# Cross-attention with a mixture of experts: the last value burst moved into the next step, the small products reordered, keys spilled ahead of queries

## What was changed

`attend_values(3)` of a batch moves from behind slot 11 of its step to slot 0 of the next step, where it reads the value tile of the older batch, and the copy of its result (`ots`) moves with it to slot 1 of ScalarE. K0 moves from slot 3 to 2, ahead of Q, OT from 0 to 4, AT from 5 to 6 and V2 from 7 to 8; OT and K0 change places in the list that gives the banks. The evictions follow. The tiles of the second norm's transposes and of the logits change places between `sa[0]` and `sa[1]`. SyncE issues the upper keys, the upper queries, the lower keys and the lower queries in this order, where queries came before keys.

```diff
-    JOBS = ["xT", "OT", "Q", "K0", "K1", "AT", "V01", "V2", "MT", "WO"]
+    JOBS = ["xT", "K0", "Q", "OT", "K1", "AT", "V01", "V2", "MT", "WO"]
...
-    turned2 = sa[0][:, 0:HALVES * S]
-    logits_out = sa[1][0:S, 0:E]
+    turned2 = sa[1][:, 0:HALVES * S]
+    logits_out = sa[0][0:S, 0:E]
...
-    JOB_AT = {"xT": 0, "OT": 0, "Q": 2, "K0": 3, "K1": 4, "AT": 5, "V01": 6, "V2": 7, "MT": 9, "WO": WO_AT}
+    JOB_AT = {"xT": 0, "K0": 2, "Q": 2, "OT": 4, "K1": 4, "AT": 6, "V01": 6, "V2": 8, "MT": 9, "WO": WO_AT}
...
-                sp.wait_ge(q_hi, i + 2)
-                for r in (0, 1):
-                    sp.dma_start(spill[w, r, :, :, T:ROW], qh[:, w]).then_inc(spilled[w], 16)
-                sp.wait_ge(q_lo, i + 2)
-                sp.dma_start(spill[w, 2, :, :, T:ROW], ql[:, w]).then_inc(spilled[w], 16)
                 for k in range(HALVES):
                     sp.wait_ge(k_hi[k], i + 2)
                 for r in (0, 2):
                     sp.dma_start(spill[w, r, :, :, 0:T], kh[:, w]).then_inc(spilled[w], 16)
-                if attend:
-                    sp.wait_ge(b_scored[SLOTS // 2 - 1], i)
+                sp.wait_ge(q_hi, i + 2)
+                for r in (0, 1):
+                    sp.dma_start(spill[w, r, :, :, T:ROW], qh[:, w]).then_inc(spilled[w], 16)
                 for k in range(HALVES):
                     sp.wait_ge(k_lo[k], i + 2)
                 sp.dma_start(spill[w, 1, :, :, 0:T], kl[:, w]).then_inc(spilled[w], 16)
+                sp.wait_ge(q_lo, i + 2)
+                sp.dma_start(spill[w, 2, :, :, T:ROW], ql[:, w]).then_inc(spilled[w], 16)
+                if attend:
+                    sp.wait_ge(b_scored[SLOTS // 2 - 1], i)
                 sp.wait_ge(spilled[w], in_spill(i + 1, w))
...
# ScalarE
+                if n == 1 and output:
+                    act.wait_ge(b_pv[GROUPS - 1], i - 1)
+                    reached(act, done["OT"], i - 2)
+                    nc.scalar.copy(ots[:], ot[:, 0:GROUPS * S]).then_inc(ot_out, 1)
-                if n == 2 and project:          # qf
+                if n == 3 and project:
-                if n in (3, 4) and project:     # kh
-                    half = n - 3
+                if n in (2, 4) and project:
+                    half = n // 2 - 1
-                if n == 5 and output:           # att, upper half
+                if n == 6 and output:
-                if n == 8 and find:             # vt of V2
+                if n == 9 and find:
-                if n == SLOTS and attend:
-                    act.wait_ge(b_pv[GROUPS - 1], i)
-                    reached(act, done["OT"], i - 1)
-                    nc.scalar.copy(ots[:], ot[:, 0:GROUPS * S]).then_inc(ot_out, 1)
...
# VectorE
-                if n == 1 and output:           # rsum, at
+                if n == 4 and output:
-                if n in (3, 4) and project:     # kl
-                    half = n - 3
+                if n in (3, 5) and project:
+                    half = n // 2 - 1
-                if n == 5 and norm:             # mv, ve
+                if n == 6 and norm:
-                if n == 6 and output:           # att, lower half
+                if n == 7 and output:
...
# TensorE
                     if h < 2:
-                        reached(pe, xt2_lo if h == 0 else lg_out, i - 3 if h == 0 else i - 4)
+                        reached(pe, lg_out if h == 0 else xt2_lo, i - 4 if h == 0 else i - 3)
...
-            def attend_values(g):
+            def attend_values(g, made, v):
                 for c in range(CH):
-                    pe.wait_ge(b_exp[CH * g + c], i)
+                    pe.wait_ge(b_exp[CH * g + c], made)
...
-                if attend and n >= CH + 1 and n % CH == 1:
-                    attend_values(n // CH - 1)
+                if attend and n > CH and n < SLOTS and n % CH == 1:
+                    attend_values(n // CH - 1, i, w)
+                if output and n == 0:
+                    attend_values(GROUPS - 1, i - 1, u)
                 if find and n < 8:
                     find_max(2 * n + 1)
...
# the two waits of LG and X2 for the maxima change places with their banks: H - 3 and H - 1
```

More of the change, by code:

```diff
@@ L783, in attend_values @@
                     for j in range(HG):
-                        last = MM(ot[32 * j:32 * j + DV, g * S:(g + 1) * S], vt[:, w, c, HG * g + j, :],
+                        last = MM(ot[32 * j:32 * j + DV, g * S:(g + 1) * S], vt[:, v, c, HG * g + j, :],
                                   pt[0:KC, (CH * g + c) % RING, j * S:(j + 1) * S], start=(c == 0), stop=(c == CH - 1),
@@ L863, in step @@
                     if find:
-                        pe.wait_ge(a_top[H - 3], i + 1)
+                        pe.wait_ge(a_top[H - 1], i + 1)
                     logits(i - 4)
@@ L870, in step @@
                     if find:
-                        pe.wait_ge(a_top[H - 1], i + 1)
+                        pe.wait_ge(a_top[H - 3], i + 1)
                     for a in range(HALVES):
```

## The program it belongs to

```python
def reference(x, ctx, mask, ...):
    # 32 batches, 112 queries, 375 keys, width 256, 16 heads of 16
    q = split_heads(layernorm(x) @ Wq.T + bq)
    k = split_heads(ctx @ Wk.T + bk)
    v = split_heads(ctx @ Wv.T + bv)
    s = where(mask == 0, -1e10, q @ k.T / sqrt(16))
    x = x + (softmax(s) @ v).merge_heads() @ Wo.T + bo
    h = layernorm(x)
    # 8 experts, the top 2 of a router, width 1024, gelu
    y = sum(cw[e] * (gelu(h @ w1[e].T + b1[e]) @ w2[e].T + b2[e]) for e in top2(h @ router_w.T + router_b))
    return x + layernorm(y + h) * ln_w + ln_b
```

## Baseline

| what | value |
|---|---|
| time, median of 3 runs | 1215.72 us (1211.03 to 1217.63) |
| the profiled execution's own time | 1213.23 us |
| its span | 1211.3 us |
| TensorE matmul busy in the span | 1014.7 us (84%) |
| VectorE busy | 855.1 us (71%) |
| ScalarE busy | 549.4 us (45%) |
| 300 to 400 us of the span: TensorE, VectorE, ScalarE busy | 93.14, 79.58, 65.22 us |
| granted TensorE clock there | 1.00 |
| from one K1 to the next (400.05 to 419.25 us) | 19.20 us |
| eviction of K1 to kh on ScalarE | 0.57 us, starting at 401.21 us |
| loads of the stack, issue to landing, median | 3.2 us |

### Its profile

How to read it: one execution, slowest core, us unless ns; L and a number is a source line. 1 busy time by engine, 2 the same in 40 slices (tenths; PEclk the granted TensorE clock), 3 DMA queues, 4 the chain that set the end, 5 groups by cost and what they waited for, 6 DMA issues and landing times. The chain is left out here.

```text
span 1211.3 us, 32661 instructions
## 1 busy us (share of the span) xinstructions
PE 1014.7 (84%) x10534; PEld 798.9 (66%) x10535; DVE 855.1 (71%) x2534; ACT 549.4 (45%) x1241; POOL 431.8 (36%) x428
## 2 busy tenths in 40 slices
PE   1589999999999999999999315999999999999371
PEld 1356666666766666666766214888888888888351
DVE  5687777778777877777786694666666666666268
ACT  1256666666666666666665102333333333333143
POOL 4332323232332323233230043344444444442165
PEclk9689999999999999999999656999999999999786
DMA  9644656565555555655552422111111111120494
GB/s 214 157 140 138 174 157 169 155 172 155 166 166 161 169 148 172 165 159 166 161 149 78 172 118 86 37 52 52 43 43 52 52 43 43 52 50 30 113 252 144
DMA packets 131273, 149.17 MB, mean 123 GB/s; under 512 B 37324, under 2 KB 117016, under 8 KB 130072
## 3 DMA queue, kind: packets, MB, share of 16 engines
q1 hardware_dynamic: 123992, 130.06, 38.8%
q0 software_dynamic: 6720, 18.36, 4.9%
q10 hardware_dynamic: 512, 0.12, 0.1%
HBM read 94.03 MB, written 54.35 MB: 122 GB/s over the span
## 5 line engine op out<-in xcount | busy, mean ns | idle before, releaser
L579 DVE CUSTOM_DVE_ANT_0 sa<-sa,mask_add 112x375 f32<-112x375 f32 x512 | 270.8, 569 | 33.6 <-PE sa L755 33.2
L423 ACT ACTIVATE pt<-sb 125x448 f32<-125x448 f32 x384 | 208.8, 545 | 122.8 <-PE sb L771 95.7
L1294 ACT ACTIVATE g<-hb,b 128x256 f32<-128x256 f32 x280 | 117.3, 470 | 269.2 <-PE hb L1258 269.2
L755 PE MATMUL sa<-stack 96*112 96x375 f16 x512 | 159.7, 345 | 45.7 <-DVE top L579 23.7
L1324 DVE CAST hh<-g 128x512 f16<-128x512 f32 x140 | 69.4, 496 | 122.6 <-ACT g L1294 122.6
L1256 PE MATMUL hb<-xt,w1h 128*128 128x256 f16 x560 | 153.7, 274 | 1.7 <-DVE xt L1317 1.7
L1257 PE MATMUL hb<-xt,w1h 128*128 128x256 f16 x560 | 153.7, 274 | 0.0
L1258 PE MATMUL hb<-xt,w1l 128*128 128x256 f16 x560 | 153.6, 274 | 0.0
L1270 PE MATMUL yb<-w2h,hh 128*128 x560 | 152.6, 273 | 0.0
L1272 PE MATMUL yb<-w2h,hl 128*128 x560 | 152.6, 273 | 0.0
L1271 PE MATMUL yb<-w2l,hh 128*128 x560 | 152.6, 273 | 0.0
(11 more groups left out here) (231 smaller groups left out, 2243.7 us busy)
## 6 DMA issues: line engine op xcount, KB each, us to landing
stack<-spill SPq DMA_DIRECT2D x192, 149.8 KB, 3.2
w_in<-in_w SPq DMA_DIRECT2D x32, 512.0 KB, 4.6
ct<-in_ctxT SPq DMA_DIRECT2D x32, 375.0 KB, 3.2
spill<-kh SPq DMA_DIRECT2D x64, 187.5 KB, 3.4
w_halves<-w_out SPq DMA_DIRECT2D x32, 256.0 KB, 3.3
spill<-qh SPq DMA_DIRECT2D x64, 112.0 KB, 2.5
y<-y SPq DMA_DIRECT2D x16, 448.0 KB, 11.8
spill<-kl SPq DMA_DIRECT2D x32, 187.5 KB, 3.5
```

Of the source, the lines that this page charges most:

```text
L423: nc.scalar.activation(pt[0:KC, n % RING, :], sbk[n % NS][0:KC, 0:HG * S], ACT.Exp, scale=SCORE_SCALE).then_inc(b_exp[n], 1)
L579: V.tensor_tensor_reduce(sa[h % NA][0:S, 0:T], sa[h % NA][0:S, 0:T], mask_add[:], 1.0, -3.0e38, ALU.add, ALU.max, top[:, u, h:h + 1]).then ...
L755: MM(sa[h % NA][0:S, 0:T], stack[0:96, u, h // 2, T + q:T + q + S], stack[0:96, u, h // 2, 0:T], start=True, stop=True).then_inc(a_scored[ ...
```

## Measured

Run time went up by 5.6%.

The changed kernel takes 1282.63 us (median of 4 runs, 1281.86 to 1283.58) against 1214.18 us (4 runs): a ratio of 1.0563, 95% interval 1.053 to 1.0597. It is 5.6% slower, outside the predicted range of 1190 to 1243 us.

What follows compares the result with a forecast made beforehand. TensorE, nearly saturated, alone would allow 18.4 us a step (1192 us), but the K1-spill-reload chain, growing past its slack, holds 19.2 to 19.5: plus 0 to 9 us over 30 steps, middle 4, giving 1219 us, range 1190 to 1243.

Steps and rivals of the forecast that it cites:

- idle 0.53 us in front of the last burst: TensorE's wait for exponentials before the last value burst, 0.53 us in the step shown; the change was to remove it.
- chain named as the danger: K1, its eviction, spill, reload, next batch's first score; predicted to grow 0.9 to 1.2 us and make TensorE wait.
- likeliest case: The point forecast of 1219 us: freed TensorE time becomes a wait at the first score, 19.2 to 19.5 us a step.
- the chances: Odds given for the changed kernel's time: faster 0.36, same 0.27, slower 0.37.
- 0.8 us of slack: Before the change, reload's third part lands near 411.5 and the score at 412.28 reads it: about 0.8 us spare.
- K1 was to end 0.4 us later: With the 0.77 us burst between first score and K1, K1's end after that score moves back about 0.4 us.
- waits for maxima ahead of K1: TensorE's waits for VectorE's running maxima, 0.7 us; some might go, as K0 and K1 evictions are read one slot later.
- the lower keys' spill at 11.7 us: Lower keys' spill after the first score: 11.7 us against 10.8 before, from K1's eviction at 9.2 and two issue pairs.
- the prediction's landing: Before the change, the reload's third part lands 3.2 us after its issue, near 411.5; the reload starts at 407.54.

## Looking back

### Why the prediction was wrong

**The main cause.** The change lengthens the chain by which a step feeds the next one: product K1, its eviction, six spills, the reload, and then the first score product of the batch just loaded. The kernel before had next to no slack in it. The reload starts 16.8 us after a step's first score instead of 14.5, and the next first score follows 4.7 us behind its start in both kernels, so the step grew from 19.2 to 21.5 us; over some 30 steps that is about the 68 us measured. Beside it, the engines' own path (TensorE's waits for banks that VectorE empties late) is nearly as long, so that neither cure works alone. With the reload made to take the spill of the batch before, for which it need not wait, the kernel went from 5.6% slower than before to 3.2%. With VectorE emptying those banks first it went to 5.2%, and 1.9 us a step then showed up as a wait for the reload. With both it was 1.7% faster than before. By parts of the change: the moved burst alone cost 1.6%, all the rest without it 4.2%, and the order of the spills nothing.

**What held.** The idle 0.53 us in front of the last burst did go. The chain named as the danger was the right one, and it does what was said: the time freed on TensorE comes back as waits at the head of the next step. But the likeliest case, 1219 us, was next to no change, and the chances left both ways open.

**The step that failed** is the growth of that chain: "the chain grows by 0.9 to 1.2 us against 0.8 us of slack". It grew by 2.3 us at the start of the reload in the steps read, by 2.6 in the mean, for two reasons, and the slack was smaller too.
- K1 was to end 0.4 us later after the first score, less than the 0.77 us of the burst put ahead of it, with no reason given. It ended 1.4 us later (9.53 against 8.15 us). The burst takes 0.7 us from its start to the next product. The waits for maxima ahead of K1, of which the prediction thought that some might go, are 0.63 us in the step read against 0.36 in the step before the change. OT, which now stands right ahead of K1 and needs the bank of K0, waits 0.18 us. The last 0.2 us is not taken apart here.
- The prediction put the lower keys' spill at 11.7 us and let the queries' lower half follow "behind them", without counting it. The lower keys were issued 12.9 us after the score and the queries' lower half at 13.5, where the last spill of before was issued at 10.9. The upper queries used to be spilled from 0.6 us ahead of K1's end on; moving Q behind K0 made all six spills start 0.7 us behind it. Putting the old order of the spills back changed nothing (a ratio of 1.0563 again), as the queries themselves come late.
- Of the 0.8 us of slack the changed kernel used 0.25 (the mean time from the reload's start to the next first score fell from 4.85 to 4.60 us). Where the reload itself was waited for, in the kernel with VectorE's order changed, the first score ran 4.3 to 4.6 us after its start, and not the 4.0 us of the prediction's landing.

**What was left out** are two new delays on the engines.
- Banks: K1 and V01 share a bank, and the attention's transpose and V2 another, at the same distance in slots as before. What moved is the eviction against the maxima: VectorE takes K1's lower half one slot later, behind two more maxima, and the attention's behind the last two maxima, which end as V2 is due. V01 waits 0.50 us and V2 0.76 us a step, OT 0.18: 1.44 us. The kernel in which VectorE takes these evictions ahead of the maxima has none of the three waits. A reading of the order in which VectorE meets the evictions would have shown it; the prediction weighed those evictions only as something that might shorten.
- A copy of 112 x 6 numbers (the norm's statistics) on VectorE: freed of the burst's result, ScalarE casts the next context earlier and GpSimd subtracts it earlier, just ahead of this copy, which then took 1.33 us in the median instead of 0.17. With the burst alone put back it took 0.17 us again. This was a price where the reload did not hide it: with the reload early, keeping the two apart took the kernel from 3.2% slower to 0.5%, and steps from 20.1 and 21.6 us in turn to 20.1 to 20.3 throughout. With the reload late it was worth 1% at most, as the time came back as a wait at the head of the step (1.62 us against 1.26 on the same chip).

**Why the list of waits after the change did not name the cause.** In the changed kernel no step of the steady part waits for the reload. TensorE waits for the banks and, at the head of the step, for the transfer of the score maxima into the reloaded stack (3.5 KB, issued by ScalarE). The end of that wait follows the reload: it comes 4.10 to 4.30 us after the reload's start in all 13 waits from 300 to 600 us, but 2.3 to 3.0 us after the transfer's own issue. In the step read the transfer was issued at 404.82, 1.5 us after the reload's start, and waited for until 407.56; with the reload moved forward the scores ran 1.84 us behind its issue without waiting. The Trainium skill, "DMA: Bandwidth & Descriptors", section "Issuing engines are not separate DMA queues", has it that transfers from different engines run on the same 16 DMA engines and interleave. The traces agree: 1.84 us or less without the reload beside it, 2.74 us with it.

**What stays open.** The trace says that the first scores follow the reload's start, but no run slowed or sped the maxima's transfer alone. A removal of the reload's wait also moved the reload forward in time, so it cannot tell the wait from the traffic. And the two paths run side by side: each removal shows only what the other leaves, so the 5.6% cannot be divided between them.

### What to carry to other kernels

When a saturated engine is relieved of a bubble, list every chain that returns to it in the next round (here spill and reload, the maxima's transfer, the banks) with its slack in the step as it is, and count each transfer and each eviction in it one by one; the smallest slack is the most that the change can win. Two chains of like length hide one another: take both away in one run before calling either harmless. And where a product or its eviction changes its slot, look up what the evicting engine does ahead of that eviction in its own order, and when the next user of the bank is due.

### What the runs showed of the hardware that was not expected

- A copy of 112 x 6 32-bit numbers on VectorE took up to 1.54 us in place of 0.17 us where GpSimd had begun a subtraction of two tiles a moment before; in the step read it took 1.23 us and ended with the subtraction (409.72 and 409.69 us). Where the copy began first (412.82 against 413.28 us, in the kernel before), it took 0.17 us. The Trainium skill, "SBUF — State Buffer", section "SBUF: two separate sides", describes a pair of memory ports that the two engines share as "an exclusive lock, not a bandwidth split", which goes to the one that starts first. The trace agrees, with these numbers.
- A transfer of 3.5 KB was waited for until 2.3 to 3.0 us after its issue in the changed kernel, and until 3.2 to 3.9 us with GpSimd's subtraction held back; on the chip of the latter, with the reload out of the way as well, 1.84 us were enough.
